# Attention: two value blocks ahead of every second pair, and the other pairs begin with the keys' low part

**Profile.** One profiled execution on the slowest core, in us unless ns is written; L12 is line 12 of the kernel. 1 busy time (PEld: TensorE's weight loads), 2 busy tenths in 40 slices (PEclk: granted clock), 3 DMA queues, 4 the chain that ended last, 5 costly groups with the idle time before them and its releaser, 6 DMA issues. The chain is left out here.

```text
span 2191.3 us, 95992 instructions
## 1 busy us (share of the span) xinstructions
PE 2093.7 (96%) x41952; PEld 1003.6 (46%) x41968; DVE 1712.2 (78%) x2219; ACT 1109.0 (51%) x2095; POOL 1028.2 (47%) x1339
## 2 busy tenths in 40 slices
PE   7995999999999999999999999999997499999998
PEld 4562333333333333333333333333333266666665
DVE  5774888888888888888888888888885577777775
ACT  3563555555555555555555555555553244444444
POOL 2332666666666666666666666666662000000000
PEclk9997999999999999999999999999999699999999
DMA  5778121232322323123221232212100422222320
GB/s 156 233 238 175 23 51 24 47 48 39 53 24 48 47 38 54 24 48 47 39 53 24 48 48 41 51 24 48 24 14 15 144 68 82 82 82 78 84 86 32
DMA packets 313227, 141.48 MB, mean 65 GB/s; under 512 B 213764, under 2 KB 298372, under 8 KB 312756
## 3 DMA queue, kind: packets, MB, share of 16 engines
q1 hardware_dynamic: 294676, 118.47, 26.3%
q10 hardware_dynamic: 18208, 17.68, 2.7%
HBM read 91.44 MB, written 44.66 MB: 62 GB/s over the span
## 5 line engine op out<-in xcount | busy, mean ns | idle before, releaser
L780 PE MATMUL s_ps<-e_shift,stat_e 128*32 128x512 f16 x12288 | 848.8, 382 | 3.0 <-POOL stat_e L684 3.0
L746 DVE TENSOR_REDUCE neg_max<-s_ps 128x2 f32<-128x1024 f32 x512 | 627.1, 1225 | 246.7 <-PE s_ps L796 246.2
L680 POOL TENSOR_TENSOR stat_k<-q_rep,mask_b 128x128 f16<-128x128 f16 x1024 | 479.0, 499 | 512.4 <-PE s_ps L796 506.6
L712 ACT ACTIVATE probs<-s_ps,shift 128x512 f32<-128x512 f32 x1024 | 647.5, 683 | 48.6 <-ACT shift L708 1.5
L752 DVE STREAM_TRANSPOSE pt<-probs 128x1024 f32<-128x1024 f32 x513 | 633.2, 1234 | 0.0
L684 POOL TENSOR_TENSOR stat_e<-q_shift,mask_r 128x1024 f16<-128x1024 f16 x256 | 484.8, 1894 | 0.0
L780 PEld LDWEIGHTS s_ps<-e_shift,stat_e 128*32 128x32 f16 x12288 | 281.4, 96 | 438.5 <-issue 201.0
L812 PE MATMUL o_ps<-pt,vq 32*32 32x256 f32 x16992 | 393.9, 388 | 26.1 <-DVE pt L741 22.4
L708 ACT ACTIVATE shift<-neg_max 128x2 f32<-128x2 f32 x512 | 104.2, 204 | 617.0 <-DVE neg_max L746 617.0
L780 PE MATMUL s_ps<-k_rep,stat_k 128*32 128x512 f16 x4096 | 398.4, 379 | 0.0
L1049 POOL TENSOR_TENSOR rstd<-vare,half 128x4 f32<-128x4 f32 x16 | 16.1, 1006 | 427.9 <-DVE vare L1091 427.9
(11 more groups left out here) (156 smaller groups left out, 1853.2 us busy)
## 6 DMA issues: line engine op xcount, KB each, us to landing
k_rep<-qk_scratch SPq DMA_DIRECT2D x62, 256.0 KB, 5.2
qk_scratch<-qk SPq DMA_DIRECT2D x96, 128.0 KB
x_in<-in_x SPq DMA_DIRECT2D x19, 512.0 KB, 6.0
o_scratch<-o_acc SPq DMA_DIRECT2D x68, 128.0 KB, 3.6
v_scratch<-v_sb SPq DMA_DIRECT2D x16, 512.0 KB
vq<-v_scratch SPq DMA_DIRECT2D x64, 128.0 KB, 4.4
inv<-inv_scratch SPq DMA_DIRECT2D x32, 256.0 KB
pv<-o_scratch SPq DMA_DIRECT2D x32, 256.0 KB
```

The source lines that it names most:

```text
L680: last_ = nc.gpsimd.tensor_tensor(stat_k[:, slot, u], q, m, ALU.mult)
L712: nc.scalar.activation(probs[:, pp, u * T:(u + 1) * T], s_ps[:, pp, u], ACT.Exp, bias=shift[:, pp, u:u + 1], scale=SOFT).then_inc(exp_done, 1)
L746: nc.vector.tensor_reduce(neg_max[:, pp], s_ps[:, pp], AX.X, ALU.max, negate=True)\
L780: last_ = nc.tensor.matmul(s_ps[32 * g:32 * g + 32, half, u], stat(g), moving(g), start=start, stop=stop, skip_group_check=True)
```

**Timings so far.**

| what | value |
|---|---|
| profiled execution, its own time | 2193.11 us |
| its span | 2191.3 us |
| PE busy, share of the span | 2093.7 us, 96% |
| DVE busy, share | 1712.2 us, 78% |
| ACT busy, share | 1109.0 us, 51% |
| POOL busy, share | 1028.2 us, 47% |
| L746 row maximum on DVE, mean | 1225 ns |
| L752 transpose on DVE, mean | 1234 ns |
| L708 scaled maximum on ACT, mean | 204 ns |
| L712 exponential on ACT, mean (two a pair) | 683 ns |

**Computes.**

```python
scores_K = jnp.einsum('bhqd,bhkd->bhqk', Q, K)
scores_E = rel_to_abs(jnp.einsum('bhqd,rhd->bhqr', Q, E))
att = jax.nn.softmax((scores_K + scores_E) / np.sqrt(dh), axis=-1)
O = jnp.einsum('bhqk,bhkd->bhqd', att, V)
```

**Change tried.** The value blocks go in twos ahead of every even pair, and none goes ahead of an odd pair. An odd pair begins with its low round, right behind the low round that ends the even pair; that low round starts the accumulation, it waits for both exponentials of the pair two before, and the odd pair ends with the keys' high part. The value blocks are four pairs behind their chunk, not three.

```diff
--- before.py
+++ after.py
@@ -560,7 +560,7 @@
     PAIRS = CH // 2
     KB = 32
     NC = T // KB
-    LAG = 3
+    LAG = 4
     FILL_A, FILL_B = 8, 22
     q_rep, q_shift, k_rep, head_in = keep["q_rep"], keep["q_shift"], keep["k_rep"], keep["head_in"]
     e_shift, e_in = keep["e_shift"], keep["e_in"]
@@ -781,21 +781,31 @@
                                                  start=start, stop=stop, skip_group_check=True)
                     return last_
 
+                def low_round(start, stop):
+                    for g in range(G):
+                        for u in (0, 1):
+                            high = slice(u * BG * DH, (u + 1) * BG * DH)
+                            last_ = nc.tensor.matmul(s_ps[32 * g:32 * g + 32, half, u],
+                                                     stat_k[high, slot, 2 * half + u, g], k_rep[hp][high, 1, g],
+                                                     start=start, stop=stop, skip_group_check=True)
+                    return last_
+
+                if half:
+                    pe.wait_ge(exp_done, n + 2)
+                    low_round(True, False)
                 for u in (0, 1):
-                    pe.wait_ge(exp_done, n + u + 1)
-                    if half == 0 and u == 0:
-                        pe.wait_ge(stat_ready, sets)
+                    if not half:
+                        pe.wait_ge(exp_done, n + u + 1)
+                        if u == 0:
+                            pe.wait_ge(stat_ready, sets)
                     at = S - 1 - step - u
                     for i, (ql, el) in enumerate(((u, 0), (1 - u, 0), (u, 1))):
                         strips(u, lambda g: stat_e[:, slot, 2 * half + u, ql, BG * g:BG * g + BG],
-                               lambda g: e_shift[hp][:, el, at:at + T], i == 0, False)
-                    strips(u, lambda g: stat_k[:, slot, 2 * half + u, g], lambda g: k_rep[hp][:, 0, g], False, False)
-                for g in range(G):
-                    for u in (0, 1):
-                        high = slice(u * BG * DH, (u + 1) * BG * DH)
-                        last_ = nc.tensor.matmul(s_ps[32 * g:32 * g + 32, half, u],
-                                                 stat_k[high, slot, 2 * half + u, g], k_rep[hp][high, 1, g],
-                                                 start=False, stop=True, skip_group_check=True)
+                               lambda g: e_shift[hp][:, el, at:at + T], not half and i == 0, False)
+                    last_ = strips(u, lambda g: stat_k[:, slot, 2 * half + u, g], lambda g: k_rep[hp][:, 0, g],
+                                   False, bool(half))
+                if not half:
+                    last_ = low_round(False, True)
                 last_.then_inc(s_ready, 1)
 
             def values_begin(n):
@@ -823,15 +833,17 @@
                     alone(pe, passage_pe)
                     for cp in range(NCH):
                         for i in range(PAIRS):
-                            if i < LAG:
-                                values(1 - hp, cp, NC - LAG + i)
-                            else:
-                                if i == LAG:
-                                    if cp:
-                                        pe.wait_ge(v_in[hp], 16 * G * (hh + 1))
-                                        alone(pe, passage_pe)
-                                    values_begin(hh * (2 * NCH) + (hp * NCH + cp))
-                                values(hp if cp else 1 - hp, 1 - cp, i - LAG)
+                            if i == LAG:
+                                if cp:
+                                    pe.wait_ge(v_in[hp], 16 * G * (hh + 1))
+                                    alone(pe, passage_pe)
+                                values_begin(hh * (2 * NCH) + (hp * NCH + cp))
+                            if i % 2 == 0:
+                                for c in (i - LAG, i - LAG + 1):
+                                    if i < LAG:
+                                        values(1 - hp, cp, NC + c)
+                                    else:
+                                        values(hp if cp else 1 - hp, 1 - cp, c)
                             sets = hh * (4 * NCH * SETS) + (hp * NCH * SETS + cp * SETS + i // 2 + 1) * 2
                             scores(hp, cp * CH + 2 * i, hh * (2 * S) + (hp * S + cp * CH + 2 * i), i // 2 % 2, i % 2, sets)
             for c in range(NC - LAG, NC):
```

**Estimate beforehand.** TensorE was taken to bound the attention: 0.12 us saved per two pairs, 31 us over 256, against 15 us of chunk waits if only some is recovered, likely net 16 to 30 us; forecast 2171 us, range 2145 to 2195.

**After the run.** Change in run time: +0.59%.

The changed kernel takes 2206.96 us (median of 4 runs, 2205.2 to 2210.14) against 2194.29 us: the ratio is 1.0059 with a 95% interval of [1.0042, 1.0076]. The change makes the kernel slower by 12.7 us.

The account below looks back on a forecast made before the run.

Parts of the forecast that it names:

- the low rounds: TensorE, low rounds of two pairs made adjacent: one change of the weights' row count fewer, priced at 0.11 us.
- the value blocks: TensorE, blocks in twos: each further block costs 0.70 us, not 0.56, giving back up to 0.14 us of 0.22.
- The chunk waits: At a chunk's second pair, the odd pair waits 0.5 us for exponentials behind ScalarE's copy; 15 us over 32 chunks.
- The other side: Strongest slower case: adjacent low rounds keep 0.33 us each, changes save nothing, chunk waits stay, about 2209 us; slower 0.11.

**Why the prediction was wrong.**

The forecast was 2171 us, in a range of 2145 to 2195, and faster with a chance of 0.80; the kernel took 2207, 12.7 us more than before. TensorE did bound the attention, as the forecast had it, and its terms were the right ones: the low rounds (the last part of the keys, 64 rows of weights, now next to each other), the value blocks (32 rows of weights, now next to each other too), and a wait of TensorE at each chunk's start (a pair is two steps of 128 rows, and a chunk is the 16 pairs of half a head). Two of the three were mis-sized, both in favour of the change.

**The main cause.** Two losses outweigh the gain of the adjacent low rounds: value blocks next to each other cost 20.4 us, and waits for exponentials at the chunks' starts cost 20.3 us, against 31.8 us gained. With 3.3 us outside the attention's scores that makes the 12 us by which the two profiled spans differ. Each loss was also measured alone. With ScalarE's copy of the sums moved behind the exponentials that the odd pair waits for, the changed kernel took 2186.8 us, 20 less (15.8 less in the attention's scores); with the value blocks in twos and the old order of rounds, the kernel took 2217.5 us, 23.6 more than the kernel before (20.8 more in the attention's scores).

**The adjacent low rounds: right.** The forecast priced a change of the weights' row count at 0.11 us and expected two such changes fewer in every two pairs, one at the low rounds and one at the value blocks. The first came: two adjacent low rounds take 555 ns where two single ones took 2 x 340, and over 256 times two pairs that is 32 us less. The Trainium skill, page "TensorEngine Tiling (Array Packing)", section "Key Properties", says that changing the tiling mode drains TensorE; the trace fits that, with 216 ns from a round to the next of its kind and 318 to 340 where the kind changes, but doesn't show the draining itself.

**The value blocks: the step that failed.** The forecast took a further block at 0.70 us, from three blocks in a row at the end of the attention, and had that give back up to 0.14 us of the 0.22 that fewer changes would save; it then took 0.12 us as the saving per two pairs, more than that leaves. Measured, the second block costs 1424 - 666 = 758 ns, dearer than the lone block's 666 with its change included. So nothing of the blocks' changes was saved, 0.09 us was lost, and the steady state gained 5.70 - 5.67 = 0.03 us per two pairs: 8 us, not 31. The 0.70 was a mean over two unequal blocks: TensorE is busy for 0.74 us with one block, for 1.49 with two and for 2.13 with three, so the second costs 0.75 and only the third 0.64. Even 0.70 was dearer than a lone block's 0.67, so the row of three had said that grouping the blocks saves nothing.

**The chunk waits: found, too small.** The forecast had the odd pair wait 0.5 us in each of 32 chunks, 15 us in all "if only some is recovered". The idle time is 0.43 us each (13.8 us, 32 times), but a low round in flight runs out before it, and from start to start each wait costs 0.63 us, 20 us in all. Nothing is recovered, as TensorE has no slack to recover it from.

**The other side.** The forecast's way to a slower time, 2209 us, was that adjacent low rounds save nothing and the chunk waits stay. The time came out 2 us from it by chance: the low rounds did save, and the blocks took most of it back.

**What a second block waits for.** The trace has every matmul record's start (medians over the steady state). A lone block behind a low round has its 32 records in two sweeps, the second 240 ns after the first; they start 6.7 ns apart, but for the last few of each sweep, which come up to 17 ns apart. Of the second of two adjacent blocks one record starts 456 ns after the first block's first; the other 15 of its first sweep start only from 649 ns on, 16.7 ns apart. The kernel before has the same pattern where three blocks stand in a row at the attention's end: one record of the second at 456 ns, the next at 650. With ScalarE's copy moved as above and the second block put between the even pair's two steps, both sweeps of both blocks come 6.7 ns apart, a block takes 645 ns, and the kernel took 2182.1 us. So a block is quick when other matmuls run ahead of it and slow right behind another block. That the instructions arrive too slowly in the second case would fit, but is not shown: a block is 32 matmuls and 32 weight loads. The Trainium skill, page "TensorE: Matmul & The Clock Gate", gives TensorE's queue depth as 64 in its first table; as an estimate from that figure, such a queue would hold just one block ready. No run here measures the queue, so the place of the block is shown as the cause, and what holds the instructions back is not.

**What to carry to other kernels.**

A saving per change of tile shape holds only if the work between the changes doesn't itself get dearer: look for a place in the trace where the new order already occurs (here, three blocks in a row at the attention's end) and read its price from the start of every record, not from a mean over the row. When an order of work on the bottleneck engine moves, follow the helper engine's own queue as well: a copy that was harmless ahead of the exponentials became a wait because the matmuls it waits for end later and the round that needs the exponentials comes earlier, and moving that copy by one pair was worth 20 us. Count a wait on a pipelined engine from start to start, not by its idle time.

**What the runs showed of the hardware.**

At a granted clock of 1.00 a block of 32 small matmuls and 32 weight loads took 645 ns up to the next round behind a 128-row round and 666 behind a 64-row round. Two blocks next to each other took 1424 or 1425 ns whichever round stood ahead, so the second costs 758 to 779 ns. An idle time of 0.43 us on TensorE cost 0.63 us from start to start: a low round took its full 0.41 us before the idle time, where the next round otherwise starts 0.22 us after it.
